# The opening of the maximum pass in units of 1024 columns

## The diff under test

The 64 chunks of head 0 become 32 units of 1024 columns, four to a row of 128 queries: two products into two neighbouring banks (4 and 5, or 6 and 7), then one reduction (unit 0 of a row, VectorE) or one copy (units 1 to 3, ScalarE) over both. The row of head 1 in the opening and all later chunks stay single. A unit waits for the last earlier unit whose banks it shares. The core of the diff:

```diff
+    WIDE_UNITS = MT * NCH // 2
+    UNITS = WIDE_UNITS + (HEADS - 1) * NM
+    def chunks(u):
+        return (2 * u, 2) if u < WIDE_UNITS else (u + WIDE_UNITS, 1)
+    def units(M):
+        return range(4 * M, 4 * M + 4) if M < MT else range(NCH * M - WIDE_UNITS, NCH * M - WIDE_UNITS + NCH)
     def reducers(M):
-        return (0, 4) if M < MT else (0, 3, 6)
+        return (0,) if M < MT else (0, 3, 6)
     def copies(M):
-        return NCH - len(reducers(M))
+        return NCH - (2 if M < MT else 3)
-    def mbank(k):
-        b = 4 + k % 4 if k < EARLY else 6 + k % 2
-        return m.ps[:, b * CH:(b + 1) * CH]
+    def first_bank(k):
+        return 4 + k % 4 if k < EARLY else 6 + k % 2
+    def mbank(u):
+        k, n = chunks(u)
+        return m.ps[:, first_bank(k) * CH:(first_bank(k) + n) * CH]
+    def held_by(u):
+        k, n = chunks(u)
+        v = [w for w in range(u) if set(range(first_bank(chunks(w)[0]), first_bank(chunks(w)[0]) + chunks(w)[1]))
+             & set(range(first_bank(k), first_bank(k) + n))]
+        return v[-1] if v else None
...
-            def max_product(k):
+            def max_product(u):
+                k, n = chunks(u)
                 h, i = k // NM, k % NM
-                if k >= 4:
-                    read(pe, k - (4 if k < EARLY else 2))
+                if held_by(u) is not None:
+                    read(pe, held_by(u))
...
-                pe.matmul(mbank(k), m.qs[0:C, h, mt * 128:(mt + 1) * 128], m.ks[0:C, h, ch * CH:(ch + 1) * CH],
-                          start=True, stop=True).then_inc(s["max_mm"], 1)
+                for c in range(n):
+                    ins = pe.matmul(mbank(u)[:, c * CH:(c + 1) * CH], m.qs[0:C, h, mt * 128:(mt + 1) * 128],
+                                    m.ks[0:C, h, (ch + c) * CH:(ch + c + 1) * CH], start=True, stop=True)
+                ins.then_inc(s["max_mm"], 1)
...
-                act.activation(m.mx[:, M % 2, i, :], mbank(k), ACT.Copy).then_inc(s["copied"], 1)
+                act.activation(m.mx[:, M % 2, i:i + n, :], mbank(u).rearrange("p (i n) -> p i n", i=n), ACT.Copy)\
+                   .then_inc(s["copied"], 1)
...
             for M in range(EARLY // NCH):
-                mine = [M * NCH + i for i in reducers(M)]
+                mine = [units(M)[i] for i in reducers(M)]
                 reduce_chunk(mine[0])
                 if M > 0:
                     fold_halves(M - 1)
-                reduce_chunk(mine[1])
+                for u in mine[1:2]:
+                    reduce_chunk(u)
                 if M > 0:
                     finish(M - 1)
```

More of the change, by code:

```diff
@@ L305, in attention_phase, with by_dve, dve_has, act_has @@
     PER_PAIR = 4
+    WIDE_UNITS = MT * NCH // 2
[4 more added lines that the diff above has]
+        return range(4 * M, 4 * M + 4) if M < MT else range(NCH * M - WIDE_UNITS, NCH * M - WIDE_UNITS + NCH)
     def reducers(M):
-        return (0, 4) if M < MT else (0, 3, 6)
+        return (0,) if M < MT else (0, 3, 6)
     def copies(M):
-        return NCH - len(reducers(M))
[L315 to L330, removed]
+        return NCH - (2 if M < MT else 3)
+    def by_dve(u):
+        k, n = chunks(u)
+        return k % NCH // n in reducers(k // NCH)
+    def dve_has(u):
+        return sum(by_dve(i) for i in range(u + 1))
+    def act_has(u):
+        return u + 1 - dve_has(u)
+    def read(eng, u):
+        if by_dve(u):
+            eng.wait_ge(s["reduced"], dve_has(u))
         else:
-            eng.wait_ge(s["copied"], act_has(k))
+            eng.wait_ge(s["copied"], act_has(u))
     def slot(T):
@@ L338, in acc, with before @@
         return m.ps[32 * g:32 * g + 32, (4 + c) * CH:(5 + c) * CH]
-    def mbank(k):
-        b = 4 + k % 4 if k < EARLY else 6 + k % 2
-        return m.ps[:, b * CH:(b + 1) * CH]
+    def first_bank(k):
+        return 4 + k % 4 if k < EARLY else 6 + k % 2
+    def before(M):
+        return act_has(units(M)[0] - 1) if M else 0
+    def mbank(u):
[6 more added lines that the diff above has]
+        return v[-1] if v else None
     def row_bank(h):
@@ L435, in early @@
         i = g - (len(groups) - EARLY // NCH)
-        return range(NCH * i, NCH * (i + 1)) if i >= 0 else ()
+        return units(i) if i >= 0 else ()
     def beside(r):
-        k = EARLY + PER_PAIR * r
-        return list(range(k, k + PER_PAIR)) if k < HEADS * NM else []
+        u = EARLY - WIDE_UNITS + PER_PAIR * r
+        return list(range(u, u + PER_PAIR)) if u < UNITS else []
     PAIRS = TT // 2
@@ L538, in _ @@
             pe.wait_ge(s["high"], len(groups))
-            turn_row(0, EARLY - 1)
+            turn_row(0, EARLY - WIDE_UNITS - 1)
             pe.wait_ge(s["ones"], 16)
@@ L550, in _ @@
                 if last:
-                    turn_row(h + 1, min(EARLY + PER_PAIR * r, HEADS * NM) - 1)
+                    turn_row(h + 1, min(EARLY - WIDE_UNITS + PER_PAIR * r, UNITS) - 1)
                 if not last:
@@ L564, in _, with copy_chunk @@
         def _(act):
-            def copy_chunk(k):
-                if by_dve(k):
+            def copy_chunk(u):
+                if by_dve(u):
                     return
+                k, n = chunks(u)
                 M = k // NCH
-                i = act_has(k) - 1 - (act_has(M * NCH - 1) if M else 0)
-                act.wait_ge(s["max_mm"], k + 1)
+                i = n * (act_has(u) - 1 - before(M))
+                act.wait_ge(s["max_mm"], u + 1)
                 if i == 0 and M >= 2:
                     act.wait_ge(s["folded"], M - 1)
-                act.activation(m.mx[:, M % 2, i, :], mbank(k), ACT.Copy).then_inc(s["copied"], 1)
+                act.activation(m.mx[:, M % 2, i:i + n, :], mbank(u).rearrange("p (i n) -> p i n", i=n), ACT.Copy)\
+                   .then_inc(s["copied"], 1)
             def row(h):
@@ L629, in filters, with reduce_chunk @@
                     filter_piece()
-            def reduce_chunk(k):
+            def reduce_chunk(u):
+                k, n = chunks(u)
                 M = k // NCH
[L633 to L638, removed]
+                i = reducers(M).index(k % NCH // n)
+                dve.wait_ge(s["max_mm"], u + 1)
+                dve.tensor_reduce(m.pmax[:, M, 1 + i:2 + i], mbank(u), AX.X, ALU.max).then_inc(s["reduced"], 1)
             def fold_halves(M):
@@ L643, in fold_halves @@
                 v = m.mx[:, M % 2, :, :]
-                dve.wait_ge(s["copied"], before(M) + 2 * half)
+                dve.wait_ge(s["copied"], before(M) + (copies(M) // 2 if M < MT else 2 * half))
                 link(dve.tensor_tensor(v[:, 0:half, :], v[:, 0:half, :], v[:, half:2 * half, :], ALU.max))
@@ L650, in fold_rest @@
                 v = m.mx[:, M % 2, :, :]
-                dve.wait_ge(s["copied"], before(M) + n)
+                dve.wait_ge(s["copied"], before(M + 1))
                 for i in [i for i in range(1, n // 2)] + ([n - 1] if n % 2 else []):
@@ L657, in close_max @@
                 dve.wait_ge(s["folded"], (h + 1) * MT)
-                dve.wait_ge(s["reduced"], dve_has((h + 1) * NM - 1))
+                dve.wait_ge(s["reduced"], dve_has(units((h + 1) * MT - 1)[-1]))
                 w = 1 + len(reducers(h * MT))
@@ L687, in _ @@
                     fold_halves(M - 1)
-                reduce_chunk(mine[1])
+                for u in mine[1:2]:
+                    reduce_chunk(u)
                 if M > 0:
                     finish(M - 1)
-                for k in mine[2:]:
-                    reduce_chunk(k)
+                for u in mine[2:]:
+                    reduce_chunk(u)
             fold_halves(EARLY // NCH - 1)
@@ L695, in _ @@
                 h, rr = r // PER_HEAD, r % PER_HEAD
-                mine = [k for k in beside(r) if by_dve(k)]
+                mine = [u for u in beside(r) if by_dve(u)]
                 M = (EARLY + PER_PAIR * r) // NCH
```

## The computation

```python
B, C, H, W = x.shape                      # 4, 96, 64, 64
heads = C // HEAD_DIM                     # 3
kv = jnp.einsum('oc,bchw->bohw', kv_w, x).reshape(B, heads, 2 * HEAD_DIM, N)
k, v = jnp.split(kv, 2, axis=2)           # N = 4096 keys
x_samp = x.reshape(B, C, hh, R, ww, R).mean(axis=(3, 5))
q_samp = jnp.einsum('oc,bchw->bohw', q_w, x_samp).reshape(B, heads, HEAD_DIM, nn_)   # nn_ = 1024
attn = jnp.einsum('bhdn,bhdm->bhnm', k, q_samp) * scale
attn = jax.nn.softmax(attn, axis=-2)      # over the keys
distribution = jnp.einsum('bhdn,bhnm->bhdm', v, attn).reshape(B, C, hh, ww)
```

## Baseline

| | before |
|---|---|
| median of 3 runs | 2396.41 us (2384.12 to 2411.25) |
| profiled execution, its own time | 2401.03 us |
| its span | 2399.7 us |
| PE busy | 2026.8 us (84%) |
| DVE busy | 1633.8 us (68%) |
| ACT busy | 1340.8 us (56%) |
| mean granted TensorE clock | 0.899 |

### Profiler output for the unedited kernel

How to read it: one execution, slowest core, us unless ns; L and a number is a source line. 1 busy time by engine, 2 the same in 40 slices (tenths; PEclk the granted TensorE clock), 3 DMA queues, 4 the chain that set the end, 5 groups by cost and what they waited for, 6 DMA issues and landing times. The chain is left out here.

```text
span 2399.7 us, 33378 instructions
## 1 busy us (share of the span) xinstructions
PE 2026.8 (84%) x12136; PEld 1175.2 (49%) x12136; DVE 1633.8 (68%) x2748; ACT 1340.8 (56%) x2664; POOL 166.5 (7%) x209
## 2 busy tenths in 40 slices
PE   0799979799699997989868998798986899878896
PEld 0322256588342225658823223567872322446794
DVE  3778864754667886475477888637737889845566
ACT  0687632544468763264548785335635787524464
POOL 1000010300100001030010000111001000102101
PEclk9999979888669997989978999898978899989997
DMA  5300000000130000000112000000013100000001
GB/s 172 85 1 1 1 1 1 1 1 1 54 85 1 1 1 1 1 1 1 27 46 67 1 1 1 1 1 1 1 27 84 29 1 1 1 0 1 1 1 53
DMA packets 15350, 45.40 MB, mean 19 GB/s; under 512 B 5222, under 2 KB 6887, under 8 KB 14536
## 3 DMA queue, kind: packets, MB, share of 16 engines
q1 hardware_dynamic: 15180, 43.17, 6.9%
HBM read 22.98 MB, written 6.29 MB: 12 GB/s over the span
## 5 line engine op out<-in xcount | busy, mean ns | idle before, releaser
L592 ACT ACTIVATE arena<-ps 128x1024 f32<-128x1024 f32 x384 | 386.4, 1025 | 58.4 <-PE ps L502 55.3
L518 PE MATMUL ps<-arena 128*32 128x512 f32 x1536 | 371.1, 605 | 0.0
L518 PE MATMUL ps<-arena,ones 128*32 128x512 f32 x1536 | 371.1, 605 | 0.0
L275 DVE SCALAR_TENSOR_TENSOR arena<-arena,lepew 128x1024 f32<-128x1024 f32 x288 | 357.8, 1279 | 2.6
L573 ACT ACTIVATE arena<-ps 128x512 f16<-128x512 f32 x512 | 281.6, 602 | 102.9 <-PE ps L492 95.9
L492 PE MATMUL ps<-arena,query_stack 96*128 96x512 f16 x768 | 247.8, 412 | 47.0 <-DVE partial_max L635 36.6
L635 DVE TENSOR_REDUCE partial_max<-ps 128x1 f32<-128x512 f32 x256 | 176.7, 690 | 107.1 <-PE ps L492 104.3
L502 PE MATMUL ps<-query_stack,arena 97*128 97x512 f16 x768 | 204.9, 390 | 4.8 <-ACT query_stack L577 4.8
L492 PEld LDWEIGHTS ps<-arena,query_stack 96*128 96x128 f16 x768 | 64.0, 102 | 259.6 <-DVE partial_max L635 99.5
L518 PEld LDWEIGHTS ps<-arena 128*32 128x32 f32 x1536 | 73.3, 110 | 195.4 <-issue 186.9
L973 PE MATMUL ps<-arena,conv_high 128*96 128x512 f16 x288 | 118.6, 412 | 27.9 <-DVE arena L1052 27.9
(11 more groups left out here) (202 smaller groups left out, 3802.0 us busy)
## 6 DMA issues: line engine op xcount, KB each, us to landing
arena<-arena SPq DMA_DIRECT2D x72, 128.0 KB, 2.3
arena<-in_x SPq DMA_DIRECT2D x20, 384.0 KB, 6.2
x_image<-in_x SPq DMA_DIRECT2D x4, 1536.0 KB, 9.2
out<-x_image SPq DMA_DIRECT2D x16, 384.0 KB, 3.0
dft_second<-in_tf SPq DMA_DIRECT2D x1, 3168.0 KB, 16.9
query_stack<-arena SPq DMA_DIRECT2D x36, 64.0 KB, 2.0
idft_first<-in_ui SPq DMA_DIRECT2D x1, 2112.0 KB, 15.6
arena<-arena SPq DMA_DIRECT2D x12, 170.0 KB, 3.3
```

Of the source, the lines that this page charges most:

```text
L275: return dve.scalar_tensor_tensor(out=dst, in0=src, scalar=w, in1=dst, op0=ALU.mult, op1=ALU.add)
L518: ins = pe.matmul(acc(c, g), w, m.e[:, (2 * r + g % 2) % 4, c * CH:(c + 1) * CH], start=rr == 0, stop=rr == PER_HEAD - 1)
L592: act.activation(m.e[:, T % 4, :], slot(T), ACT.Exp).then_inc(s["exped"], 1)
```

## Timing with the edit

The kernel now needs 1.7% more time.

With the change the kernel takes 2439.43 us (median of 4 runs, 2429.51 to 2452.92) against 2403.83 us of the kernel before beside it (4 runs, 2384.12 to 2415.75): a ratio of 1.0172, 95% interval 1.0124 to 1.0220. It is slower, by some 36 to 41 us. The profiled execution took 2435.23 us, its span is 2433.9 us, and its mean granted clock 0.880 against 0.899.

A forecast was written before the change was run, and what follows sets the result against it. VectorE was taken to bound the opening rows at 3.70 us; 0.08 us saved against new bank waits gave +0.1 to +0.25 us for 32 rows, +3 to +8 us. Expected 2400 us, range 2386 to 2416, mostly from run spread.

The forecast's parts named there:

- VectorE bounds the row at 3.70 us: Head 0's row-by-row maximum in each image's opening: VectorE never idles, so it sets the 3.70 us row.
- one reduction of 1024 saves some 0.08 us: Opening rows: one reduction of about 1.22 us replaces two of VectorE's, a floor of 3.62 us a row.
- two pairs make a loop: Opening rows: VectorE's unit and second copy share a pair, 3.65 us; VectorE waits 0.2 to 0.3 us a row.
- the openings cost 3 to 8 us more: Net +0.1 to +0.25 us for each of 32 wide rows in the openings, which hold about 133 us.
- a row at half the clock could cost 0.9 us more: Openings at the lower clock: TensorE bounds and waits for readers; 0.9 us in each of 36 rows, 2429 us.
- the other ways to slower: Everything making the kernel slower by over 1%, chance 0.10 in all; only the lower-clock case was spelled out as strongest.

## Review

### Why the prediction was wrong

The change joined two score products into one PSUM unit of two banks, with one read over both, in the stretch that opens each image's maximum pass. The prediction was no change (2400 us, 2386 to 2416); measured were 2439.4 against 2403.8 us, 1.7% slower.

The main cause is TensorE's granted clock. In the trace of the changed kernel it fell from 2.4 to 1.2 GHz at the start of two of the four openings, against one of four before, and an opening takes 49.8 us at half the clock instead of 34.8. The third image's opening, which went from the full clock to half, alone gives 16.1 of the 34.2 us between the two profiled executions. The clock falls 2 to 4 us after an opening's first product, behind two idle times of TensorE: a wait of 1.15 us for a DMA, which was there before, and then a new one of 0.89 us, as a reader of 1024 columns holds both banks of a pair and there are only two pairs. Idle in the 4 us around the first product is 2.04 us, against 1.28 us before.

Four runs show it. Filling the DMA wait with two products whose result is thrown away, and changing nothing else, took the changed kernel to 2384.4 us (ratio 0.996), with all four openings at the full clock. The kernel before with its single reads, but with waits for both banks of a pair, had all four openings at half the clock and cost 1.2% (2431.5 us). Those same waits with the filler cost nothing (2381.8 us, ratio 0.995). A third pair of banks took the loss away as well (2401.0 us, ratio 1.0015), by another way: the clock fell in two openings there too, but it rose again inside them, and a row at half the clock took 5.07 us instead of 5.71.

Point by point:

- That VectorE bounds the row at 3.70 us, and that one reduction of 1024 saves some 0.08 us: right. The reduction takes 1225 ns, and with three pairs of banks, where VectorE waits for nothing, a row took 3.63 us.
- That two pairs make a loop that, with the projection in TensorE's order, lets the next row's products be ready only after 3.8 to 3.96 us: right in mechanism and close in size. Rows take 3.65 and 3.92 us in turn, 3.79 on average; VectorE waits 0.19 us in every second row, where 0.2 to 0.3 us in every row was forecast.
- That the openings cost 3 to 8 us more: right only for a clock that stays. With the filler in both kernels an opening is 34.7 against 33.7 us, 4 us for the four images.
- That a row at half the clock could cost 0.9 us more, 2429 us in all: given a chance of 0.10 together with the other ways to slower. A row costs 0.64 us more there (5.71 against 5.07). The time that it gave is near the measured one by luck: it laid 0.9 us on the rows of all four openings, and the longer rows give 5.3 us in an opening that is at half the clock in both kernels, while going from the full clock to half gives 15 us.
- The step that failed is the one between the last two, a term that the sum put at nothing without a reason: that the new waits could bring more openings to half the clock. It left every opening at the clock that it had before, and reckoned all of them at the full one (36 rows of 3.70 us, 133 us), where the four openings before took 145.6 us in the trace. The term measured 16.1 us in the third image's opening alone, and the openings together took 23.6 us more. It is not the longer rows that bring it: a small memset of VectorE in each row of the kernel before made the rows longer still (3.86 us) with no new wait for banks, and the time stayed (ratio 1.0018, one opening of four at half the clock as before). The range, built from the spread of the kernel before, was therefore too narrow on one side.

The Trainium skill tells in "TensorE: Matmul & The Clock Gate", section "A second HAM failure mode: psum-queue depth-cycling", of a kernel that cycles through PSUM banks and in which TensorE idles briefly between groups of products, often enough for its clock to swing between the two levels. The traces agree in part: with single reads and waits for both banks of a pair all four openings had a granted clock of 0.52 to 0.53, but the clock fell once, at the start of each, and did not swing inside it. By that rule alone the rows' own waits would be to blame, and there the runs say more: with the filler the same waits leave the clock at 0.99 to 1.00.

What stays open: in which openings the clock falls. The first image's opening after the change has the same idle time as the second's, 2.04 us, and kept its clock; so did three of four openings before, with 1.29 to 1.35 us. The waits for both banks of a pair, with 1.48 to 1.61 us, had four of four fall in the one execution that was traced, more than the change with its 2.04 us. So more idle time at the start goes only roughly with more openings at half the clock, and no run shows why the clock came back inside an opening with three pairs of banks alone. Nor was the rest of the distance settled. The stage behind the attention took 3.2 us more in the two images of the change whose opening fell, but with the pair waits in only one of four such images, and before in none. The later layers take 285 to 300 us an image, and vary as much in the kernel before.

### What to carry to other kernels

Before units are made wider in the same PSUM, count the units that are left: with two, each reader holds half the space, and TensorE waits for the first reader already at the start of the stage (0.89 us here). Where a profile shows the granted clock at half in some passes of one stage and at full in others, price both, and reckon with a new wait of TensorE moving the shares. Here the stage was cheaper to mend by giving TensorE work to throw away in the wait ahead of it (ratio 0.996) than by a third pair of banks (1.0015).

### What the runs showed of the hardware

- Two products of 96x96 by 512 in fp32, thrown away, were worth more than the whole change: 55 us between the changed kernel's 2439.4 us and 2384.4 us with them (as ratios to the kernel before beside each, 1.017 and 0.996). Of the 54.1 us between the two profiled executions 30.4 lie in the openings.
- Once the clock had fallen in an opening of the changed kernel, it stayed at half to the opening's end, although TensorE was busy for 44.6 of 49.8 us; at the full clock it was busy for 26.7 of 34.8 us and kept it. A high busy share in a trace is no sign of the full clock. With single reads and waits for both banks of a pair it was busy for 44.5 of 46.3 us, at a granted clock of 0.53.
- Of 12 openings in three kernels with the filler none ran at half the clock; of 20 without it (the kernels before and after, longer rows, three pairs, pair waits) ten did, two of them in part. In each of the ten the clock fell 2 to 4 us after the opening's first product.
